# Outer columns of the box sums and square sums: from VectorE to GpSimd

## The edit

Both small operations, with the waits that belong to them, move from VectorE's program to GpSimd's, at the same steps of the common list. The arithmetic and the semaphores that are raised stay. GpSimd's completion also waits until the means that it uses are written.

```diff
+                elif what == "fix":
+                    done = CHUNKS * (i - 1) + c
+                    pool.wait_ge(s_c1, XG1 * i)
+                    pool.wait_ge(s_s[i - 1], KT * (c + 1))
+                    short = window_sums(done).rearrange("p t (r w) -> p t r w", w=PITCH)
+                    for side in range(2):
+                        a = WINDOW_W // 2 + side * (W - 2)
+                        ins = nc.gpsimd.tensor_tensor(
+                            short[:, :, :, a:a + 2], short[:, :, :, a:a + 2],
+                            cut5[:, :, 2 * side:2 * side + 2].unsqueeze(2).to_broadcast([P, KT, ROWS, 2]), ALU.add)
+                    ins.then_inc(s_fix, 1)
+                elif what == "energy":
+                    done = CHUNKS * (i - 1) + c
+                    pool.wait_ge(s_qw, KT * (done + 1))
+                    cut = buffer(done)[0][:, 1, :, :].rearrange("p t (r w) -> p t r w", w=PITCH)
+                    for side in range(2):
+                        a = WINDOW_W // 2 + side * (W - 2)
+                        ins = nc.gpsimd.tensor_tensor(
+                            cut[:, :, :, a:a + 2], cut[:, :, :, a:a + 2],
+                            k("taps")[:, 2 * side:2 * side + 2].unsqueeze(1).unsqueeze(1).to_broadcast(
+                                [P, KT, ROWS, 2]), ALU.mult)
+                    ins.then_inc(s_tap, 1)
...
-                elif what == "fix":
-                    done = CHUNKS * (i - 1) + c
-                    dve.wait_ge(s_s[i - 1], KT * (c + 1))
...
-                        ins = nc.vector.tensor_tensor(
...
-                    ins.then_inc(s_fix, 1)
                 elif what == "energy":
...
-                    dve.wait_ge(s_qw, KT * (done + 1))
...
-                        ins = nc.vector.tensor_tensor(
...
-                    ins.then_inc(s_tap, 1)
```

More of the change, by code:

```diff
@@ L1181, in do @@
                                                      ALU.subtract).then_inc(s_s[i - 1], 1)
-                elif what == "fix":
-                    done = CHUNKS * (i - 1) + c
-                    dve.wait_ge(s_s[i - 1], KT * (c + 1))
-                    short = window_sums(done).rearrange("p t (r w) -> p t r w", w=PITCH)
-                    for side in range(2):
-                        a = WINDOW_W // 2 + side * (W - 2)
-                        ins = nc.vector.tensor_tensor(
-                            short[:, :, :, a:a + 2], short[:, :, :, a:a + 2],
-                            cut5[:, :, 2 * side:2 * side + 2].unsqueeze(2).to_broadcast([P, KT, ROWS, 2]), ALU.add)
-                    ins.then_inc(s_fix, 1)
                 elif what == "energy":
@@ L1204, in do @@
                                                      ALU.subtract).then_inc(s_qw, 1)
-                    dve.wait_ge(s_qw, KT * (done + 1))
-                    cut = buffer(done)[0][:, 1, :, :].rearrange("p t (r w) -> p t r w", w=PITCH)
-                    for side in range(2):
-                        a = WINDOW_W // 2 + side * (W - 2)
-                        ins = nc.vector.tensor_tensor(
-                            cut[:, :, :, a:a + 2], cut[:, :, :, a:a + 2],
-                            k("taps")[:, 2 * side:2 * side + 2].unsqueeze(1).unsqueeze(1).to_broadcast(
-                                [P, KT, ROWS, 2]), ALU.mult)
-                    ins.then_inc(s_tap, 1)
                 elif what == "edge":
```

## The program it belongs to

```python
def _L1_conv_ref(x):
    w0, w1, w2 = (1, 5, 20)
    s = box_sum(box_sum(x, 1, w0), 2, w1)          # 5 pixels along a row
    num = box_sum(s * s, 3, w2)                    # 20 channels
    d = box_sum(box_sum(box_sum(x * x, 1, w0), 2, w1), 3, w2)
    norm = c0[:, None] * c1[None, :]               # pixels of each window that lie in the image
    denum = d * norm[None, :, :, None]
    return jnp.nan_to_num(num / denum, nan=FILL)

# layer 0: shifted and plain 1x1 convolutions, gated by a small network, projected by w_p
x = x + _L0_conv_ref(_gn(x), w_h, b_h, w_c, b_c, w_r1, b_r1, w_r2, b_r2, w_p, b_p)
# layer 1: the ratio of two windowed sums
x = x + _L1_conv_ref(_gn(x))
```

## Where the time went without the edit

| what | value |
|---|---|
| time, median of 3 runs | 328.44 us (328.0 to 328.56) |
| the profiled execution's own time | 327.66 us |
| span of the profiled core | 324.0 us |
| spans of the 8 cores | 320.3 to 324.4 us |
| TensorE (PE) busy | 253.3 us, 78% |
| VectorE (DVE) busy | 247.3 us, 76% |
| ScalarE (ACT) busy | 171.5 us, 53% |
| GpSimd (POOL) busy | 88.2 us, 27% |

### Profiler output for the unedited kernel

One profiled execution on the slowest core, in us unless ns is written; L12 is line 12 of the kernel. 1 busy time (PEld: TensorE's weight loads), 2 busy tenths in 40 slices (PEclk: granted clock), 3 DMA queues, 4 the chain that ended last, 5 costly groups with the idle time before them and its releaser, 6 DMA issues.

```text
span 324.0 us, 3866 instructions; the slowest of 8 cores (320.3 to 324.4 us)
## 1 busy us (share of the span) xinstructions
PE 253.3 (78%) x1214; PEld 133.3 (41%) x1214; DVE 247.3 (76%) x496; ACT 171.5 (53%) x261; POOL 88.2 (27%) x137
## 2 busy tenths in 40 slices
PE   0053508999999978979899999999996765999960
PEld 0043505545555544533354545555452322444520
DVE  1778486479898728846879998989898699999440
ACT  3441725344354244456436757675755958999430
POOL 3949291031230324300321310131021212224110
PEclk9999999999999999995999999999999987799995
DMA  7999330158998134581027857627650562578993
GB/s 179 295 330 242 107 89 27 51 196 175 219 255 263 55 120 159 173 261 43 18 61 170 204 95 211 113 56 118 215 89 18 96 99 35 77 125 129 126 149 89
DMA packets 26416, 44.79 MB, mean 138 GB/s; under 512 B 7258, under 2 KB 20920, under 8 KB 26397
## 3 DMA queue, kind: packets, MB, share of 16 engines
q1 hardware_dynamic: 21389, 33.49, 36.2%
q0 software_dynamic: 5008, 11.07, 21.9%
HBM read 13.43 MB, written 19.45 MB: 101 GB/s over the span
## 4 chain that ended last, share of the span: by engine, by line
PE 43%; DVE 30%; DMA 9%; ACT 7%; SPq 4%; issue 4%; DVEq 0%; ACTq 0%
PE ps_md L1380 26%; DMA stg<-in_xP 5%; DVE sums L1202 5%; PE ps_nums L1281 5%; PE ps_md L1281 4%; DVE hl L1202 3%; PE ps_nums L1349 2%; DVE ef L1053 2%; DVE sums L1179 2%; SPq L574 2%; DMA xin<-in_xP 2%; DVE xin L1239 2%; DVE st L1142 1%; PE ps_nums L1287 1%; ACT xq L883 1%
## 5 line engine op out<-in xcount | busy, mean ns | idle before, releaser
L1380 PE MATMUL ps_md<-hl,w 128*128 128x448 f16 (+1 forms) x378 | 80.5, 358 | 2.7 <-DVE w L1128 2.7
L1380 PE MATMUL ps_md<-sh,w 128*128 128x448 f16 (+3 forms) x294 | 64.1, 358 | 4.5 <-ACT x L873 4.5
L574 POOL DMA_DIRECT2D sh<-hl x84 | 40.4, 489 | 96.4 <-PE ps_md L1380 86.6
L873 ACT ACTIVATE x<-ps_md,yb 128x448 f32<-128x448 f32 x42 | 26.3, 633 | 54.1 <-PE ps_md L1380 45.7
L1380 PEld LDWEIGHTS ps_md<-hl,w 128*128 128x128 f16 x378 | 37.1, 99 | 39.6 <-DVE w L1128 4.1
L1380 PEld LDWEIGHTS ps_md<-sh,w 128*128 128x128 f16 (+1 forms) x294 | 28.5, 99 | 33.4 <-ACT x L873 5.5
L1142 DVE BATCH_NORM_STATS2 st<-x 128x6 f32<-128x464 f32 x42 | 26.2, 635 | 17.4 <-ACT x L873 17.4
L1281 PE MATMUL ps_md<-sums,cst 128*128 128x448 f32 x60 | 26.6, 541 | 0.9 <-DVE edge L1223 0.9
L1281 PE MATMUL ps_nums<-sums,cst 128*128 128x448 f32 x60 | 26.6, 540 | 0.6 <-DVE w L1239 0.6
L1202 DVE TENSOR_TENSOR_SCAN sums<-xq 128x464 f32<-128x464 f32 x24 | 25.2, 1107 | 0.0
L980 DVE BATCH_NORM_STATS2 st<-xin 128x6 f32<-128x448 f32 x27 | 15.0, 613 | 10.0 <-DMA xin<-in_xP 10.0
(11 more groups left out here) (187 smaller groups left out, 403.9 us busy)
## 6 DMA issues: line engine op xcount, KB each, us to landing
out_xP<-x SPq DMA_DIRECT2D x13, 703.5 KB, 5.6
xin<-in_xP SPq DMA_DIRECT2D x9, 672.0 KB, 6.7
sh<-hl SPq DMA_DIRECT2D x84, 56.0 KB, 2.6
out_xP<-w POOLq DMA_DIRECT2D x5, 703.5 KB, 7.8
out_xP<-xin POOLq DMA_DIRECT2D x4, 703.5 KB, 7.2
out_xP<-stg POOLq DMA_DIRECT2D x4, 703.5 KB, 7.3
sums<-in_xP SPq DMA_DIRECT2D x4, 672.0 KB, 13.5
hl<-stg SPq DMA_DIRECT2D x3, 672.0 KB, 8.0
```

The lines of the kernel that those rows point to most:

```text
L574: eng.dma_start(sh[row:row + EACH, SLOT[c], parts, 2:2 + CPX], hl[place:P:SHIFT_PERIOD, tiles, src_parts, a:a + CPX]).then_inc(ready[SLOT[ ...
L873: nc.scalar.activation(x1_rows(n, c), pixels(ps_m[m % 2][:, a:a + CPX]), ACT.Identity, bias=yb[:, n:n + 1], scale=1.0 / WS).then_inc(s_me, 1)
L1380: last = nc.tensor.matmul(ps_m[m % 2][:, 0:CPX + e], w16[0:k_rows, i, f, wpart, n * P:(n + 1) * P], rhs, start=(t == 0), stop=(t == len(te ...
```

## On the chip

Run time went up by 1.1%.

The changed kernel takes 332.28 us (median of 4 runs, 330.97 to 333.22) against 328.22 us for the kernel before in the same comparison: ratio 1.0112, 95% interval 1.0078 to 1.0147, some 4 us slower. All times and ratios in this text leave out three executions of 340 to 345 us in the experiments, in which two cores of one die ran at a lower clock.

The account below looks back on a forecast made before the run. No single engine was taken as the limit throughout. A 0.9 us gain by 250 us, ScalarE's train still starting 0.6 us later, and about as much coming back sum close to zero: 328.3 us, range 326.8 to 329.9 us.

Parts of the forecast that it names:

- 0.45 us for a pair on GpSimd: GpSimd's two small tensor operations: estimated 0.2 us each, 0.45 us for a pair with its semaphore.
- The queue: Last round: GpSimd's chunk 1 scaling and edge copies precede chunk 2's completion, 0.45, 1.14 and 0.45 us; ScalarE starts 0.6 us later.
- expected time back: Last round: about 0.6 us returns where VectorE no longer runs the pairs and ScalarE's later 0.77 us wait is partly filled.
- The gain of 0.9 us by 250 us: Removing VectorE's small operations: about 0.3 us before the first mean is taken off, 0.6 us more before 250 us.
- The rival: GpSimd pairs of 1 us or more delay ScalarE's train over 1 us further, giving 329.8 us; slower overall had chance 0.31.

## Looking back

### Why the prediction was wrong

The forecast was 328.3 us, near no change, with a range to 329.9 us; the kernel takes 332.28 us. An operation here is a pair of GpSimd instructions: the completion adds to the outer columns of a chunk's box sums (a chunk is 8 image rows), and ScalarE squares the result; the scaling multiplies those of its square sums, and DMA then copies the rows at the edges. The main cause of the loss: these pairs, 0.5 us when undisturbed, took 1.5 to 2.8 us where VectorE was already running a scan or another instruction with two inputs in SBUF when they started, and in the last stage they stand in GpSimd's in-order queue between one of ScalarE's squares and the next. That stage became 5.95 us longer, from the second image's normalization to chunk 6's square (48.17 to 54.12 us, medians of the 8 cores). With the pairs replaced by memsets of the same columns, order and waits kept, 4.13 us of it came back; at most 0.6 us of this, up to chunk 2's square, is because a memset is shorter than an undisturbed pair. The other 1.82 us stay with the unchanged order of GpSimd's queue. That kernel took 326.44 us, 0.9901 of the kernel before in its comparison against 1.0112 with the pairs; this fall in time also holds 1.17 us of the round before the last stage, where no pair was held up and the memsets are only shorter.

- **The mis-sized term: 0.45 us for a pair on GpSimd.** It was estimated from a memset of 48 columns (0.16 us). Undisturbed it was right, 0.50 us. The scaling of chunk 1 took 2.02 us at 269.06 us, in the middle of VectorE's scans. A memset reads nothing and was not held up: a pair took 0.21 us in a run of scans. It could not show what an operation that reads would cost.
- **The queue was foreseen, but not all of its waits, and not its loop.** The prediction had scaling, edge copies and completion one behind another between the end of chunk 1's scans and chunk 2's square, in sum 2.04 us (0.45 + 1.14 + 0.45). It was 4.81 us, from 268.96 to 273.77 us: 2.02 us for the scaling, 0.95 us from its end to the start of the copies' issue, which the sum left out (before, 0.65 us passed there, 269.36 to 270.01 us), 1.18 us for the copies, 0.53 us for the completion, and 0.13 us of hand-overs. From the normalization to that square 4.26 us were lost, where the sum comes to 1.5 us (0.6 us once the 0.9 us gained earlier are taken off). In the later cycles the prediction expected time back. There, square, edge copies, store and completion form a loop through GpSimd of 7.42 us where ScalarE alone needs 6.58 us, and another 1.69 us is lost.
- **The gain of 0.9 us by 250 us was nearly there.** From normalization to normalization the kernel gained 0.70 us (110.19 to 109.49 us, medians of the cores; six cores of the changed kernel take 109.3 to 109.6 us, two 111.0 and 111.1 us, which stays open). On the two profiled cores, which both end the first image's normalization at 140.0 us, the changed kernel was 0.41 us ahead at 162 us (TensorE starts at 162.19 instead of 162.60 us). By 235.6 us nothing of this was left: the scans at 225 us started 0.29 us earlier, but GpSimd ended the scaling at 229.28 us, VectorE before at 229.29 us, and the edge copies that wait for it set the next step. Then 0.52 us were gained where the two operations had left VectorE's chain: the logarithm in the second image's normalization starts at 248.14 instead of 248.66 us. So the forecast did not fail on this term.
- **The rival was the right one at too low a price.** The prediction named a pair of 1 us or more as the strongest way to slower and put 329.8 us on it. The scaling ahead of chunk 2's square took 2.02 us, and pairs in the later cycles up to 2.78 us.
- **Neither the hold-up nor the queue costs this alone.** With the completion of the next chunk taken ahead of the edge copies, the pairs were still held up for 2 us and more, and the kernel took 326.17 us. With only the scaling on GpSimd it took 327.38 us, with only the completion 329.82 us, against 329.17 us for the kernel before on that chip.

On the hold-up the Trainium skill, "SBUF — State Buffer", section "SBUF: two separate sides", says that VectorE and GpSimd share a pair of ports under an exclusive lock, and that of a VectorE instruction with two SBUF inputs and a GpSimd operation that reads SBUF the one that starts first keeps the other out to its end. The traces agree: pairs of 1.5 to 2.8 us behind scans and VectorE's split of the copied edge rows, 0.5 us when the scan started 0.3 us after the pair or when VectorE's operation had one input in PSUM, and 0.21 us for pairs of memsets against scans.

Left open: the kernel with the completion taken ahead (326.17 us) and the one with memsets (326.44 us) are 1% below the kernel before by the clock of the runs, some 2.7 us, while in the profiled executions their last VectorE instruction starts only 0.3 to 0.4 us earlier (medians of the cores 315.5 and 315.4 us against 315.8 us). Part of this lies in the executions that were profiled: that of the kernel before took 327.66 us, against a median of 329.17 us on the chip of the experiments, and that with the completion taken ahead 327.54 us, against a median of 326.17 us. The rest of that gain is not explained by the traces; nor is it why the loss of the changed kernel is 5.25 us by stages (5.95 less 0.70 us) and 4.06 us by median times. The comparison between pairs and memsets does not rest on it: there the same median falls from 320.9 to 315.4 us.

### What to carry to other kernels

Before a small operation moves from VectorE to GpSimd, look at what VectorE will be running when it starts: behind scans and other instructions with two inputs in SBUF, a pair of 0.5 us here took 1.5 to 2.8 us, so its price is not that of an undisturbed one, and least of all that of a memset. Then follow GpSimd's queue from one release of the bounding engine to the next: a short operation behind copy issues that wait for that same engine closes a loop. Where its inputs are ready early, put it ahead of those waits; here the pairs were then still held up, and the loss was gone.

### What the runs showed of the hardware that was not expected

- A pair of 48-column operations on GpSimd: 0.49 to 0.53 us in 19 cases, 1.47 to 2.78 us in the nine that started behind a running scan or edge split; the nine times agree to 0.05 us on seven of the eight cores (on the other, one of them takes 1.73 instead of 2.75 us).
- The other way round the disturbance is small: three scans that start while a GpSimd pair is at work take 3.22 us instead of 3.14 us (at 179.30 and 184.57 us of the changed kernel's trace).
- GpSimd's issue of edge copies starts 0.66 us (with only the scaling on GpSimd, at 272.92 us) to 0.95 us (with both, at 272.03 us) after the end of the GpSimd operation that it waits for.
